# Feed-forward weights gridded in the first group, tokens rounded on ScalarE, and new queue orders, in an attention and FP4 feed-forward kernel

## Chip, cores and metric

The kernel runs on one core of one Trainium2 chip. The metric is the device time of one execution in microseconds (us); times compared are medians of several executions. The profile is one execution, taken by the hardware profiler. Engines are called as the profile does: PE is TensorE (matmul), PEld its weight load, DVE is VectorE, ACT is ScalarE, POOL is GpSimd, SP is the sync engine, which issues all DMAs.

## What is computed

```python
def reference(x, wq, wk, wv, wo, weight, bias):       # x [1, 1024, 512]
    x = x + layernorm(attention(layernorm(x)))        # 32 heads, 8 key/value heads of 128, rotary, causal
    x = x + layernorm(ffn(layernorm(x)))

def ffn(x):                                           # weight [512, 512]
    w_q = nearest_grid(w / scale) * scale             # scale: max |w| of each group of 128, over 6
    x = clip(x, -3, 3)
    x_q = nearest_grid(x / s) * s                     # s: max |x| of each token, over 6
    return x_q @ w_q.T + bias
```

The grid is that of FP4: 0, 0.5, 1, 1.5, 2, 3, 4, 6 and their negatives. Everything else is float32.

## The kernel before

The 1024 tokens are eight tiles of 128. The eight key/value heads are eight rounds, each with its four query heads. Every float32 matrix is held as a high part (rounded to the matmul's format, a copy by ScalarE) and a low part (the rest, a subtraction), and each product is three matmuls. Per round: project queries, keys and values (P0 to P5, L580), rotate them (DVE L986 to L990, POOL L859), split them (ACT L741, DVE L1001), scores in 24 units (S0 to S23, PE L603 to L605), row maxima (DVE L1012), exponentials (ACT L756), transposes of 32 x 32 blocks (DVE L1017) that four DMAs place (D0 to D23, L475), probabilities split (E, ACT L766, POOL L864), 36 blocks of probabilities times values (O0 to O35, PE L617 to L619), their sum scaled by the inverse row sums (DVE L1033, after a save I and a load J through DRAM, L481 and L487), split (ACT L772, POOL L869), projected out (W0 to W7, PE L632) and added to y_acc (DVE L1039).

The order on each engine is not found at run time: ORDERS (L78) writes it out for six queues (the four engines with arithmetic, POOL, and the DMA queue on SP), in three parts. "first" is layer norm of x and the first round's projections and early scores; "body" is a loop of seven turns, in which the rest of one round stands beside the projections and early scores of the next (marked '); "last" is the rest of the eighth round beside the feed-forward part. Each queue works through its list and waits on semaphores. PSUM has three two-bank slots for N, P, S, X, G and H in the order in which PE uses them, one bank for W and one for O.

Feed-forward part, all in "last": w0 loads the weight (L489), Z0 (L1042) finds the 16 group scales, Y0 to Y3 (L1066) put a tile of 128 rows on the grid on DVE: divide, round to multiples of 0.5, 1 and 2 by adding and subtracting a large number (L1057), clamp (L1060 to L1064), combine and multiply by the scale. X0 to X3 transpose and split them. Per token tile: a, b (statistics, normalise and residual of attention), c, d (statistics, normalise into the one buffer `tokens`), then `grid_tokens` (L1091) on DVE: maximum, inverse, multiply, three roundings, three clamps; G (transposes of the parts on PE that also sum them), H (product), e and f (scale, bias, statistics, normalise, residual, L887), s (store). `dve_step` counts DVE's own instructions that a later one waits for.

Of the kernel before, what the change touches and what calls it, by code (L numbers as in the profile page):

```python
# [14 lines left out]
P = 128  # L15
SEQ, DIM = 1024, 512
# [3 lines left out]
KT = DIM // P  # L20
# [59 lines left out]
        N0' N1' N2' N3' N4' N5' P0' N6' P1' N7' P2' U0' P3' S0' P4' S1' S2' S3' S4' S5' P5' S6' U1' S7' O0'  # L80
        O1' O2' S8' S9' S10'""",
    ("TensorE", "body"): """
        W0 O3 O4 O5 S11 W1 S12 O6 S13 O7 O8 W2 O9 S14 S15 S16 O10 O11 S17 W3 O12 S18 O13 O14 S19 P0' S20 O15
        O16 S21 O17 S22 O18 O19 O20 S23 P1' O21 O22 W4 O23 O24 P2' O25 O26 O27 P3' O28 S0' O29 U0' O30 O31
        W5 P4' S1' O32 O33 S2' W6 S3' O34 O35 S4' S5' P5' W7 S6' U1' O0' S7' O1' O2' S8' S9' S10'""",
    ("TensorE", "last"): """
        W0 S11 O3 S12 O4 O5 W1 O6 S13 O7 O8 S14 O9 X0 W2 S15 S16 S17 O10 S18 S19 W3 X1 O11 O12 O13 O14 O15
        S20 S21 S22 S23 X2 O16 O17 O18 W4 O19 O20 O21 O22 O23 O24 O25 G0 X3 W5 O26 O27 G1 O28 O29 H0 G2 O30
        O31 W6 O32 G3 O33 O34 O35 H1 W7 H2 G4 H3 H4 G5 G6 H5 H6 G7 H7""",
    ("ScalarE", "first"): """  # L90
        K0' K1' N0' K2' N1' N2' K3' N3' L0' N4' N5' N6' N7' C0' L1' U0' C1' V0' C2' S0' C3' S1' S2' S3' L2'
        C4' L3' S4' E0' S5' U1' E1' E2' V1' C5' S6' O0' S7' E3'""",
    ("ScalarE", "body"): """
        E4 E5 S8 S9 O1 E6 S10 E7 E8 K0' O2 S11 E9 K1' S12 S13 E10 E11 O3 S14 E12 E13 E14 S15 K2' K3' S16 S17
        S18 E15 E16 S19 E17 E18 O4 E19 E20 S20 S21 E21 E22 E23 S22 E24 E25 E26 C0' E27 S23 O5 C1' C2' E28
        E29 E30 U0' E31 V0' E32 E33 O6 C3' E34 S0' E35 S1' S2' S3' O7 E0' S4' S5' C4' E1' E2' U1' L0' L1'
        C5' V1' S6' O0' L2' S7' L3' E3'""",
    ("ScalarE", "last"): """
        E4 E5 S8 S9 O1 O2 S10 E6 E7 E8 E9 S11 S12 X0 S13 b0 S14 E10 E11 O3 S15 S16 S17 E12 E13 E14 X1 S18
        E15 S19 E16 O4 b1 E17 E18 S20 S21 E19 E20 S22 E21 b2 E22 b3 X2 d0 E23 E24 E25 S23 d1 E26 O5 E27 E28  # L100
        E29 E30 X3 b4 d2 G0 E31 O6 G1 E32 d3 E33 E34 b5 E35 d4 b6 O7 d5 G2 f0 G3 b7 f1 G4 f2 d6 G5 d7 f3 f4
        G6 G7 f5 f6 f7""",
# [123 lines left out]
def sandwich_kernel(nc, x, wq, wk, wv, wo, ffn_w, ffn_b, cos, sin, causal, eye, out):  # L226
    in_first, in_body, in_last = plan()
    ctx = ExitStack()
    with ctx:
# [209 lines left out]
        def _(sp):  # L439
# [65 lines left out]
            def run(part, g):  # L505
                for kind, n, nxt in STAGES["DMA", part]:
# [24 lines left out]
                    elif kind == "l":  # L531
                        load_late()
                    elif kind == "s":
                        store(n)
# [664 lines left out]
```

## Time and profile before

| | us |
|---|---|
| median of 3 runs | 1094.75 |
| lowest and highest | 1093.15, 1094.89 |
| the profiled execution | 1095.76 |
| its span, first to last instruction | 1094.0 |
| busy: PE, DVE, POOL, ACT | 946.9, 827.4, 727.3, 528.9 |

Times in all rows are microseconds from the start of the span. Busy time is summed over instructions of an engine; matmuls overlap a little, so PE's is an upper figure. A row of the timeline gives start, duration, engine, line of the kernel, operation, tile written <- tiles read, shapes, and in brackets the idle time before it and what ended it. SPq is the issue of DMAs by SP; a row there covers several issues, and a placement of one unit is four.

### The profile page before, as it was taken

The page shows a single profiled execution, that of the slowest core. Times are in us where ns is not written, and L with a number is a line of the kernel's source. Part 1 is how long each engine was busy: PE and PEld are TensorE (multiplying, and loading weights), DVE is VectorE, ACT ScalarE, POOL GpSimd, SP SyncE. Part 2 cuts the span into 40 slices and gives each one's busy share as a digit, 9 for nine tenths or more (in the row PEclk, how much of TensorE's full clock was granted, in tenths as well). Part 3 has the DMA queues.
Part 4 walks back from the last instruction along what each step waited for, and adds up shares of the span by engine and source line. Part 5 has one row for each costly group of instructions (what it writes and reads, how often), then busy time and mean ns, then how long its engine had stood idle before and what let it go on. Part 6 is the DMA issues. An engine that isn't in the chain of part 4 may idle for free.

```text
span 1094.0 us, 16508 instructions
## 1 busy us (share of the span) xinstructions
PE 946.9 (87%) x4272; PEld 767.7 (70%) x4272; DVE 827.4 (76%) x1343; ACT 528.9 (48%) x1053; POOL 727.3 (66%) x574
## 2 busy tenths in 40 slices
PE   3979999889988999889988998899988998766664
PEld 2767778677776778777867777777867787644553
DVE  6785777767686777767786777687776778999996
ACT  3155544654455635554365445554455536244432
POOL 5447676766767675867667676777576776446775
PEclk8999899889999999899999999999999998888997
DMA  6026641655336641565156533664166524633201
GB/s 197 20 58 171 160 106 32 153 146 131 70 93 175 147 101 43 155 166 130 31 126 172 140 75 76 159 174 99 38 158 154 128 55 106 210 92 97 59 10 67
DMA packets 152521, 122.51 MB, mean 112 GB/s; under 512 B 33584, under 2 KB 132144, under 8 KB 152496
## 3 DMA queue, kind: packets, MB, share of 16 engines
q1 hardware_dynamic: 152496, 122.23, 44.0%
q8 instruction: 10, 0.16, 0.1%
q14 instruction: 15, 0.12, 0.0%
HBM read 44.43 MB, written 2.23 MB: 43 GB/s over the span
## 4 chain that ended last, share of the span: by engine, by line
issue 26%; POOL 25%; DVE 14%; PE 14%; SPq 9%; DMA 6%; ACT 3%; POOLq 1%; DVEq 0%; ACTq 0%
POOL pT L864 13%; SPq L475 8%; PE ps_s L580 7%; POOL rope_a L859 4%; POOL oT_lo L869 3%; DMA inv_b<-inverses 3%; DMA pT<-prob 3%; POOL wqkv_lo L848 2%; DVE prob L1017 2%; DVE ps_s L1012 2%; DVE rounded L1057 2%; PE ps_r L632 2%; ACT prob L756 2%; PE ps_o L617 1%; PE ps_o L619 1%
## 5 line engine op out<-in xcount | busy, mean ns | idle before, releaser
L864 POOL TENSOR_TENSOR pT<-pT,pT_hi 128x512 fp32r<-128x512 f32 x288 | 381.7, 1341 | 219.3 <-ACT pT_hi L766 219.2
L756 ACT ACTIVATE prob<-ps_s,neg_max 128x128 f32<-128x128 f32 (+7 forms) x256 | 188.6, 739 | 160.8 <-DMA pT<-prob 85.4
L766 ACT CAST pT_hi<-pT 128x512 fp32r<-128x512 f32 x288 | 168.4, 617 | 166.3 <-PE ps_o L619 130.4
L1017 DVE STREAM_TRANSPOSE prob<-prob 128x768 f32<-128x768 f32 (+4 forms) x192 | 184.8, 969 | 72.0 <-ACT prob L756 70.3
L1012 DVE CUSTOM_DVE_ANT_0 ps_s<-ps_s,mask_b 128x128 f32<-128x128 f32 (+7 forms) x256 | 189.2, 770 | 30.2 <-PE ps_s L605 29.0
L617 PE MATMUL ps_o<-pT_hi,v_hi 128*128 128x512 f32 x288 | 126.2, 438 | 75.6 <-DVE o_sb L1033 60.6
L603 PE MATMUL ps_s<-kT_hi,qT_hi 128*128 128x512 f32 (+3 forms) x384 | 138.8, 361 | 18.0 <-DVE rope_b L990 8.1
L604 PE MATMUL ps_s<-kT_lo,qT_hi 128*128 128x512 f32 (+3 forms) x384 | 136.1, 354 | 0.0
L605 PE MATMUL ps_s<-kT_hi,qT_lo 128*128 128x512 f32 (+3 forms) x384 | 135.4, 353 | 0.0
L859 POOL TENSOR_TENSOR rope_a<-rope_a,rope_b 128x1024 f32<-128x1024 f32 (+1 forms) x48 | 106.6, 2221 | 41.3 <-DVE rope_b L990 41.3
L617 PEld LDWEIGHTS ps_o<-pT_hi,v_hi 128*128 128x128 f32 x288 | 57.6, 200 | 97.8 <-issue 39.9
L580 PE MATMUL ps_s<-xT_hi,wqkv_hi 128*128 128x512 f32 x384 | 122.4, 400 | 0.7 <-DVE xT_lo L964 0.7
L580 PE MATMUL ps_s<-xT_hi,wqkv_lo 128*128 128x512 f32 x384 | 121.6, 398 | 0.0
L580 PE MATMUL ps_s<-xT_lo,wqkv_hi 128*128 128x512 f32 x384 | 121.6, 398 | 0.0
L619 PE MATMUL ps_o<-pT,v_hi 128*128 128x512 f32 x288 | 120.9, 420 | 0.0
L1033 DVE TENSOR_TENSOR o_sb<-ps_o,inv_b 128x512 f32<-128x512 f32 x64 | 67.7, 1058 | 69.9 <-DMA inv_b<-inverses 69.8
L618 PE MATMUL ps_o<-pT_hi,v_lo 128*128 128x512 f32 x288 | 119.7, 416 | 0.0
L869 POOL TENSOR_TENSOR oT_lo<-o_sb,oT_hi 128x512 fp32r<-128x512 f32 x64 | 83.3, 1301 | 53.4 <-ACT oT_hi L772 53.2
L632 PE MATMUL ps_r<-wo_hi,oT_hi 128*128 128x512 f32 x256 | 101.8, 397 | 6.1 <-POOL oT_lo L869 3.9
L603 PEld LDWEIGHTS ps_s<-kT_hi,qT_hi 128*128 128x128 f32 x384 | 76.7, 200 | 38.5 <-DVE rope_b L990 11.6
L632 PE MATMUL ps_r<-wo_lo,oT_hi 128*128 128x512 f32 x256 | 100.7, 393 | 0.0
L632 PE MATMUL ps_r<-wo_hi,oT_lo 128*128 128x512 f32 x256 | 100.4, 392 | 0.0
(95 smaller groups left out, 1588.5 us busy)
## 6 DMA issues: line engine op xcount, KB each, us to landing
pT<-prob SPq DMA_DIRECT2D x192, 128.0 KB, 2.7
pT<-prob SPq DMA_DIRECT2D x192, 96.0 KB, 2.4
inv_b<-inverses SPq DMA_DIRECT2D x64, 256.0 KB, 3.5
pT<-prob SPq DMA_DIRECT2D x128, 112.0 KB, 2.5
pT<-prob SPq DMA_DIRECT2D x128, 80.0 KB, 2.2
stage<-in_L_attn_wq_dram SPq DMA_DIRECT2D x32, 256.0 KB, 3.0
stage<-in_L_attn_wo_dram SPq DMA_DIRECT2D x64, 128.0 KB, 2.8
pT<-prob SPq DMA_DIRECT2D x64, 64.0 KB, 2.1
```

Source lines behind the costliest of these rows:

```text
L580: last = nc.tensor.matmul(ps_s[:, s, i * BANK:(i + 1) * BANK], b[:, kt, head * P:(head + 1) * P], a[:, kt, columns], start=m == 0, stop=m ...
L603: nc.tensor.matmul(to, qT_hi[:, h, q_rows], kT_hi[:, c0:c1], start=True, stop=False)
L604: nc.tensor.matmul(to, qT_hi[:, h, q_rows], kT_lo[:, c0:c1], start=False, stop=False)
L605: last = nc.tensor.matmul(to, qT_lo[:, h, q_rows], kT_hi[:, c0:c1], start=False, stop=True)
L617: nc.tensor.matmul(to, v_hi[:, j, :], hi, start=j == 0, stop=False)
L632: last = nc.tensor.matmul(ps_r[:, s, :], a[:, head], b[:, h, :], start=n == 1, stop=n == 3 * REP)
L756: nc.scalar.activation(to[:, i], src, ACT.Exp, bias=neg_max[:, c:c + 1], scale=-1.0, accum_out=row_sum[:, c:c + 1]).then_inc(exp_done, 1)
L766: nc.scalar.copy(by_quad(pT_hi[:, b % HI_BUFS, :]), pT_block(b).bitcast(F32)).then_inc(pT_hi_done, 1)
L859: nc.gpsimd.tensor_tensor(a, a, rope_b[:, 0:width], ALU.add).then_inc(rope_sum, 1)
L864: nc.gpsimd.tensor_tensor(block, block.bitcast(F32), by_quad(pT_hi[:, b % HI_BUFS, :]).bitcast(F32), ALU.subtract).then_inc(pT_lo_done, 1)
L1012: nc.vector.tensor_tensor_reduce(scores, scores, mask_b[:, SEQ - width:SEQ], -1.0, 3.0e38, ALU.add, ALU.min, neg_max[:, c:c + 1]).then_inc ...
L1017: nc.vector.transpose(prob_unit(u), prob_unit(u)).then_inc(prob_turned, 1)
```

## The change

The weight is loaded at the start into the first half of y_acc, which nobody uses before the first round's end; DVE finds the scales and grids the four tiles in place in the order of "first", with the second half of y_acc as room; SP saves the result to DRAM (`q0`) and POOL clears y_acc only after that. In "last" the gridded weight is loaded whole (`y0`) and transposed. A token tile is now: scale on DVE (`d`), three roundings on ScalarE (`r`, each an activation that adds the large number and one that subtracts it, writing bfloat16), clamps on DVE (`g`). All orders are new.

```diff
             def load_weight():
-                sp.wait_ge(qkT_lo_done, upto(PAIRS, KV_HEADS - 1, PAIRS))
-                sp.wait_ge(v_transposed, upto(2, KV_HEADS - 1, 2))
-                sp.dma_start(w_whole[:, :, :], ffn_w.rearrange("(r p) i -> p r i", p=P)).then_inc(w_whole_loaded, 16)
+                sp.dma_start(w_early, ffn_w.rearrange("(r p) i -> p r i", p=P)).then_inc(w_whole_loaded, 16)
+            def save_weight():
+                sp.wait_ge(w_quant_done, 4)
+                sp.dma_start(ffn_grid.rearrange("(r p) i -> p r i", p=P), w_early).then_inc(w_saved, 16)
+            def load_grid_weight():
+                held(w_saved, 16)
+                held(qkT_lo_done, upto(PAIRS, KV_HEADS - 1, PAIRS))
+                sp.wait_ge(v_transposed, upto(2, KV_HEADS - 1, 2))
+                sp.dma_start(w_quant[:, :, :], ffn_grid.rearrange("(r p) i -> p r i", p=P)).then_inc(w_loaded, 16)
...
+            def round_tokens(t):
+                if t == 0:
+                    act.wait_ge(magic_set, 2 * len(ROUND))
+                    act.wait_ge(proj_done, upto(PAIRS, KV_HEADS - 1, PAIRS))
+                act.wait_ge(grid_scaled, t + 1)
+                if t:
+                    act.wait_ge(xgT_done, t)
+                def lift(i, to):
+                    nc.scalar.activation(to, tokens[:, :], ACT.Identity, bias=magic[:, i:i + 1],
+                                         scale=tok_inv[:, t % 2:t % 2 + 1]).then_inc(token_lifted, 1)
+                def drop(i, src):
+                    act.wait_ge(token_lifted, 3 * t + i + 1)
+                    nc.scalar.activation(rounded[:, i, :], src, ACT.Identity, bias=magic[:, 3 + i:4 + i]).then_inc(token_rounded, 1)
+                lift(0, lifted[:, :])
+                drop(0, lifted[:, :])
+                act.wait_ge(token_rounded, 3 * t + 1)
+                lift(1, lifted[:, :])
+                act.wait_ge(token_lifted, 3 * t + 2)
+                lift(2, tokens[:, :])
+                drop(1, lifted[:, :])
+                drop(2, tokens[:, :])
...
                     elif kind == "M":
+                        pool.wait_ge(w_saved, 16)
                         nc.gpsimd.memset(y_acc[:, :, :], 0.0).then_inc(memory_set, 1)
...
-            def grid_tokens(t):
+            def scale_tokens(t):
...
-                chained(nc.vector.tensor_scalar(tokens[:, :], tokens[:, :], inv, GRID_MAX, ALU.mult, ALU.mult))
+                chained(nc.vector.reciprocal(inv, top))
+                nc.vector.tensor_scalar(inv, inv, GRID_MAX, None, ALU.mult).then_inc(grid_scaled, 1)
+            def grid_tokens(t):
                 if t:
                     dve.wait_ge(xgT_done, t)
-                low, high = grid_parts(tokens[:, :])
+                low, high = clamp_parts(rounded, clamped, lambda i: dve.wait_ge(token_rounded, 3 * t + i + 1))
```

`quantised_weight` does the same operations as before, in y_acc. Of the new orders, those that the next sections speak of:

```
TensorE body:  O3 O4 O5 W0 S11 S12 S13 W1 O6 O7 O8 S14 S15 S16 O9 W2 O10 O11 O12 S17 W3 S18 ... P4' W7 S5' S6' O0' S7' P5' O1' U1' O2' S8' S9' S10'
TensorE first: N0' ... N6' P0' P1' N7' P2' P3' U0' S0' S1' S2' S3' S4' P4' S5' O0' S6' S7' P5' U1' O1' O2' S8' S9' S10'
TensorE last:  ... O15 O16 O17 X0 O18 X1 O19 G0 W4 ... O33 O34 O35 H2 G4 H3 W7 H4 G5 G6 H5 H6 G7 H7
VectorE first: ... B5' Z0' N2' N3' N4' B6' Y0' B7' P0' N5' N6' Y1' P1' N7' C0' P2' C1' C2' V0' P3' S0' S1' S2' D0' R0' D1' S3' S4' Y2' D2' D3' D4' P4' R1' Y3' S5' S6' S7' C3' D5' D6' O0' P5' D7' C4' C5' V1' R2' R3' S8'
VectorE body:  O1 S9 S10 ... S7' O0' D6' D7' P5' W7 C4' C5' R3' V1' S8'
ScalarE last:  ... E34 G2 E35 r4 f0 d5 b6 G3 O7 f1 r5 G4 d6 f2 f3 b7 r6 d7 G5 r7 G6 f4 f5 G7 f6 f7
GpSimd first:  ... L2' P4' E1' E2' M0' P5' L3' O0' E3'
DMA first:     x0' x1' e0' m0' x2' x3' K0' w0' K1' K2' K3' L0' c0' n0' L1' I0' D0' D1' L2' D2' I1' L3' D3' q0' J0' D4' ...
DMA body:      K0' K1' I3 J2 D8 D9 D10 D11 J3 ... D0' D1' D2' I0' D3' D4' J0' I1' L2' L3' D5' I2' J1' D6' D7'
DMA last:      l0 J2 I3 D8 D9 D10 J3 I4 D11 D12 D13 J4 y0 D14 ...
```

## Rows read from the trace of the kernel before

**Rows 1.** Busy us by stage: window, length, PE, PEld, DVE, ACT, POOL, clock, DMA, GB/s.

```profile
0.00:87.00 87.00, 60.86 (x260) 49.38 (x261) 66.93 (x110) 31.79 (x67) 44.32 (x42) 0.90 0.32 95
87.00:209.50 122.50, 112.52 (x502) 91.83 (x501) 86.80 (x136) 61.52 (x126) 82.01 (x58) 0.94 0.47 116
...
451.00:570.00 119.00, 110.17 (x502) 90.09 (x500) 87.13 (x138) 62.36 (x126) 83.44 (x59) 0.99 0.48 118
...
930.00:1094.00 164.00, 105.04 (x515) 79.98 (x514) 146.06 (x267) 60.96 (x103) 100.20 (x128) 0.86 0.31 89
```

**Rows 2.** The same view of the weight stretches, Z0, then Y0 to Y3.

```profile
935.14:938.80 3.66, 3.66 (x19) 3.01 (x18) 3.42 (x7) 0.00 (x0) 0.41 (x1) 1.00 0.77 233
939.77:950.27 10.50, 5.45 (x18) 3.84 (x16) 10.26 (x14) 3.57 (x7) 6.87 (x5) 0.84 0.73 250
966.32:971.70 5.38, 3.67 (x18) 2.96 (x17) 5.14 (x15) 3.11 (x6) 0.33 (x1) 1.00 0.31 77
974.59:981.93 7.34, 1.50 (x6) 0.59 (x4) 7.10 (x14) 1.78 (x4) 4.24 (x6) 0.79 0.50 116
998.74:1007.86 9.12, 3.31 (x14) 2.08 (x12) 8.88 (x14) 3.01 (x5) 7.75 (x9) 0.90 0.13 27
```

**Rows 3.** Groups by line, VectorE, last stage: count, busy us, mean ns, idle before.

```profile
L1057 DVE TENSOR_SCALAR rounded<-tokens 128x512 bf16<-128x512 f32 x36 | 22.8, 690 | 0.4
L1100 DVE TENSOR_SCALAR tokens<-tokens,tok_inv 128x512 f32<-128x512 f32 x8 | 5.0, 627 | 0.0
```

**Rows 4.** Timeline of VectorE: one clamp in Y0 and in Y2.

```profile
943.99 1.50 DVE L1062 TENSOR_SCALAR clamped<-rounded 128x1024 bf16<-128x1024 bf16 x1
...
977.69 0.41 DVE L1062 TENSOR_SCALAR clamped<-rounded 128x1024 bf16<-128x1024 bf16 x1
```

**Rows 5.** Timeline of TensorE, one round: start, duration, and waits in brackets.

```profile
463.73 0.39 PE L632 MATMUL ps_r<-wo_hi,oT_hi 128*128 128x512 f32 x1
...
466.49 0.39 PE L617 MATMUL ps_o<-pT_hi,v_hi 128*128 128x512 f32 x1
...
474.01 0.79 PE L617 MATMUL ps_o<-pT_hi,v_hi 128*128 128x512 f32 x1 [3.35 <-DVE o_sb L1033]
...
563.91 0.49 PE L617 MATMUL ps_o<-pT_hi,v_hi 128*128 128x512 f32 x1 [2.98 <-DVE o_sb L1033]
...
566.45 0.44 PE L603 MATMUL ps_s<-kT_hi,qT_hi 128*128 128x384 f32 x1 [0.89 <-DVE kT_lo L1001]
```

**Rows 6.** Timeline of SP's queue, same round: loads of inverse sums.

```profile
468.93 0.44 SPq L487 DMA_DIRECT2D inv_b<-inverses  x1
...
559.31 0.43 SPq L487 DMA_DIRECT2D inv_b<-inverses  x1
```

**Rows 7.** Timeline of the first group: a normalisation beside GpSimd's clearing.

```profile
26.07 4.96 DVE L943 TENSOR_SCALAR x_sb<-x_sb,mean_var,rstd 128x512 f32<-128x512 f32 x1 [0.45 <-POOL rstd L841]
...
27.23 3.52 POOL L904 MEMSET y_acc<- 128x4096 f32 x1
```

**Rows 8.** Chain that ended last: the weight's load today.

```profile
929.24 5.88 DMA w_whole<-in_L_ffn_weight_dram
```

**Rows 9.** Timeline after a round's last projection: rotation, sum, last key half.

```profile
554.38 0.68 DVE L986 TENSOR_TENSOR rope_a<-ps_s,cos_t 128x512 f32<-128x512 f32 x1
...
556.75 2.27 POOL L859 TENSOR_TENSOR rope_a<-rope_a,rope_b 128x512 f32<-128x512 f32 x1
...
564.96 1.44 DVE L1001 TENSOR_TENSOR kT_lo<-rope_a,kT_hi 128x512 fp32r<-128x512 f32 x1
```

**Rows 10.** Groups by line, ScalarE, last stage.

```profile
L766 ACT CAST pT_hi<-pT 128x512 fp32r<-128x512 f32 x31 | 18.4, 615 | 19.6 <-PE ps_o L619 13.4 <-DMA pT<-prob 6.0
...
L784 ACT ACTIVATE tokens<-y_acc,ln_bias,rstd 128x512 f32<-128x512 f32 x8 | 6.5, 811 | 19.5 <-DVE rounded L1064 11.8 <-DVE w_quant L1081 5.0 <-issue 2.7
```

**Rows 11.** Timeline of ScalarE: last tile, b7 and d7.

```profile
1061.21 0.82 ACT L784 ACTIVATE y_acc<-y_acc,ln_bias,rstd 128x512 f32<-128x512 f32 x1 [1.77 <-POOL ln_bias L874]
...
1073.49 0.81 ACT L784 ACTIVATE tokens<-y_acc,ln_bias,rstd 128x512 f32<-128x512 f32 x1 [5.24 <-DVE rounded L1064]
```

More of the change, by code:

```diff
@@ L369, in sandwich_kernel @@
         clamped_done = sem("clamped_done")
+        magic_set = sem("magic_set")
+        grid_scaled = sem("grid_scaled")
+        token_lifted = sem("token_lifted")
+        token_rounded = sem("token_rounded")
         xgT_done = sem("xgT_done")
@@ L530, in run @@
                         load_weight()
+                    elif kind == "q":
+                        save_weight()
+                    elif kind == "y":
+                        load_grid_weight()
                     elif kind == "l":
@@ L915, in _ @@
             nc.gpsimd.memset(minus_half[:, :], -0.5).then_inc(memory_set, 1)
+            for i, big in enumerate(ROUND):
+                nc.gpsimd.memset(magic[:, i:i + 1], big).then_inc(magic_set, 1)
+                nc.gpsimd.memset(magic[:, 3 + i:4 + i], -big).then_inc(magic_set, 1)
             pool.wait_ge(memory_set, 1)
@@ L1053, in weight_scale, with clamp_parts @@
                 chained(nc.vector.reciprocal(w_inv[:, :], w_inv[:, :]))
-            def grid_parts(src):
-                made = [counted(nc.vector.tensor_scalar(rounded[:, i, :], src, big, -big, ALU.add, ALU.add))
-                        for i, big in enumerate(ROUND)]
-                dve.wait_ge(dve_step, made[1])
+            def clamp_parts(rounded, clamped, ready):
+                ready(1)
                 low = counted(nc.vector.tensor_scalar(clamped[:, 0:2, :], rounded[:, 0:2, :], 2.0, -2.0, ALU.min, ALU.max))
-                dve.wait_ge(dve_step, made[2])
+                ready(2)
                 middle = counted(nc.vector.tensor_scalar(clamped[:, 2:4, :], rounded[:, 1:3, :], 4.0, -4.0, ALU.min, ALU.max))
@@ L1066, in quantised_weight @@
             def quantised_weight(r):
[L1067 to L1068 removed]
                 def grouped(one):
                     return one[:, r * KT:(r + 1) * KT].rearrange("p (k i) -> p k i", i=1).to_broadcast([P, KT, P])
[L1073 to L1082 removed]
+                row = w_early[:, r, :]
+                by_group = row.rearrange("p (k i) -> p k i", k=KT)
+                chained(nc.vector.tensor_tensor(by_group, by_group, grouped(w_inv), ALU.mult))
+                made = [counted(nc.vector.tensor_scalar(w_rounded[:, i, :], row, big, -big, ALU.add, ALU.add))
+                        for i, big in enumerate(ROUND)]
+                low, high = clamp_parts(w_rounded, w_clamped, lambda i: dve.wait_ge(dve_step, made[i]))
+                chained(high)
+                chained(nc.vector.tensor_tensor(w_levels, w_clamped[:, 0, :], w_clamped[:, 1, :], ALU.subtract))
+                chained(nc.vector.tensor_tensor(w_levels, w_levels, w_clamped[:, 2, :], ALU.add))
+                chained(nc.vector.tensor_tensor(w_levels, w_levels, w_clamped[:, 3, :], ALU.subtract))
+                chained(nc.vector.tensor_tensor(w_levels, w_levels, w_rounded[:, 2, :], ALU.add))
+                nc.vector.tensor_tensor(by_group, w_levels.rearrange("p (k i) -> p k i", k=KT), grouped(w_scale),
                                         ALU.mult).then_inc(w_quant_done, 1)
```

126 lines of the change are left out of this document (62 added, 64 removed).

## The prediction, made before the changed kernel was built or run

> **What bounds the kernel now.** I first cut the span where TensorE begins a new round and read each engine's busy time per stage [rows 1]: a first group of 87 us, seven rounds of 119 to 122.5 us (two of them stand; all seven take 930.0 - 87.0 = 843 us, 120.4 each), a last stage of 164 us. The three have different limits. In a round TensorE is busy 110 to 113 us of 119 to 122.5; the next engine, VectorE, has 87. In the last stage TensorE is busy 105 us of 164, GpSimd 100, ScalarE 61, but VectorE 146: there VectorE is the bound. In the first group VectorE is busy 67 us of 87 and TensorE 61.
>
> Second, what VectorE does in the last stage. Finding the weight scales and putting four weight tiles on the grid takes five stretches that sum to 36.0 us, 34.8 of them busy [rows 2]; a tile took 10.5, 5.4, 7.3 and 9.1 us. The difference goes with GpSimd: 6.9 us busy inside the slowest, 0.3 inside the fastest. One and the same clamp took 1.50 us with GpSimd at work and 0.41 without [rows 4]. Beside the weights stands the rounding of eight token tiles: 36 roundings at 0.69 us, 24 of them for tokens, and eight multiplications at 0.63 [rows 3].
>
> Third, what TensorE waits for in a round [rows 5]: 3.35 us for the scaling of query tile 3's output, 2.98 us for that of tile 0, 0.89 us for the last key half. The scalings themselves wait for the load of the inverse sums, which the DMA queue issues at 468.93 and 559.31 [rows 6], each time behind two units of eight placements. After the longest wait a matmul takes 0.79 us where one of the same form before it took 0.39, so a wait costs more than its length; in the rounds granted a clock of 0.94 to 0.96 the round is longer than in those at 0.99 [rows 1].
>
> **The change part by part.** *Last stage.* Removed from VectorE: 36 us of weight work, and 24 x 0.69 + 8 x 0.63 = 21.6 us of token work (a multiplication of one column that comes instead is neglected). That leaves 146 - 34.8 - 21.6 = 90 us busy. Added to ScalarE: per token tile three lifts at 0.81 us, the price of the same Identity with scale and bias, and three drops between 0.62 (a cast) and 0.81 [rows 10]; I take 0.70 for the bf16 output, so 4.5 us, 4.75 with the four waits for its own results, 38 us for eight. ScalarE then has 61 + 38 = 99 us, GpSimd 100, TensorE 105, VectorE 90: no engine is a bound near 164, and the end is set by a chain. I follow it on ScalarE's queue, as everything passes there. Ahead of the last normalisation of an attention tile (b7) stand the 61 us less what follows it (six activations and three casts, 6.6 us) plus six token tiles at 4.75: 83 us. From b7 the end is 32.8 us away today (1094.0 - 1061.2) [rows 11], 12.3 of them up to d7, which waits for VectorE's previous token tile; with scaling, residual, statistics and the roots alone this is about 6, and the token tile itself goes from 6 us on VectorE to 1.25 + 4.75 + 1.5 over two engines, so 28. The floor is 83 + 28 = 111 us. Walking the written order by hand with these durations, ScalarE waits some 16 us before b7: for the exponentials' placements, for the first token scale behind a queue of row maxima and transposes, and for the output tile 7. That makes 127; with GpSimd's slowing of the clamps I take 131, a gain of 33 us. Bounds: 111 to 117 (gain 47) if ScalarE hardly waits; 142 (gain 22) if the clamps of all tiles take their slow 1.5 us and the tokens run one after another at 11 us a tile. The new load of the gridded weight carries as much as today's weight load, 5.88 us [rows 8], and today's stands on the chain; it now has much of the attention to hide behind, as the first of its transposes is placed after the third block of tile 5; but queued behind it on SP are the placements from unit 14 on, and behind the late load of x, which is now first in its stage, an inverse and the placements from unit 8 on. Both are among the 16 us of waits.
>
> One sentence of the Trainium skill speaks against this half: "ScalarE: Activation LUTs", section "Rules for kernel authors", says that additions and the like belong on VectorE, not on ScalarE. The rows agree on the price: two activations (1.5 us) against one VectorE operation of 0.69 [rows 3, 10]. "Perfetto Trace Analysis", section "Optimizing Scalar/DVE Operations", allows the move where VectorE is saturated, and 146 of 164 us is that. What it would do if ScalarE then binds is rival C.
>
> *First group.* VectorE gains the 36 us (bounds: four tiles all at 5.4 give 25, all at 10.5 give 46), a load and a save of the same bytes as the 5.88 us load [rows 8], and GpSimd's clearing of the accumulator now waits for the save. What it gives back: today the clearing (3.52 us) stretches one normalisation to 4.96 us [rows 7], against 0.5 for the others, 4.5 us; it is moved late, where it stands ahead of the last rotary sum. Of VectorE's idle 87 - 67 = 20 us some 7 are waits for x at the start that nothing fills; by the new order the scales and the first weight tile fall under the first projection, the second under the second, and fill about 11. The third and fourth stand ahead of the rotations that free the banks for the last projections, so TensorE waits there with VectorE. Sum: 36 - 4.5 - 11 = 20 us; I take 19, because GpSimd has little to do at two of the four tiles. Bounds 8 (25 us of work) to 34 (46 of work, and 4 more for the save, next). The load (some 4 us at the start) lies behind x and the first projection weight and is wanted only when all eight tiles' statistics are through. The save (between 5 and 9 us after the fourth tile) has VectorE's ten or so microseconds of row maxima, transposes and scaling ahead of the last rotation as cover; queued behind the waiting DMA queue are an inverse load and the placements from unit 4 on, and behind the waiting GpSimd the last rotary sum and wo_lo. If the cover is gone it costs up to 4 us. "SBUF — State Buffer" of the Trainium skill, section "SBUF: two separate sides", says that VectorE's fast modes and GpSimd exclude each other for whole instructions; the two prices of one clamp agree [rows 4], and by that rule the four tiles cost 22 us where GpSimd is idle and 42 where it is not, which with the 3.7 us for the scales are the two bounds above.
>
> *The rounds.* No work is added. In the new queue order the save of inverse 3 is issued before the first placements and its load some 12 us after the round's begin instead of 18 [rows 6], and TensorE has an output projection (12 matmuls, 2.8 us from 463.73 to 466.49 [rows 5]) between the last block of tile 3 and the first of tile 4: the 3.35 goes. The load for tile 0 is issued ahead of unit 5, and the block that needs it stands behind the last projection (5.7 us): the 2.98 goes. Against that the last projection now stands close to the scores that need its keys. From its end run a rotation (0.68 + 0.69 + 0.68), a sum of 1.3 us (2.27 beside VectorE), a cast of 0.6 and a subtraction of 0.7 to 1.44 [rows 9]: 4.7 to 6.5 us; the cover is three small items, 2.0 us, where it was 12 (from 554.2 to 566.45 [rows 5]). So a wait of 3 to 4.5 us stands where 0.89 stood. Net: 3.35 + 2.98 + 0.89 - 3.75 = 3.5 us a round, and a little more for one slow restart less: 3.7, 26 us over seven rounds. Upper bound 5.4 a round (38 us) if that wait hides too; at the other end a loss of 1 us a round (+7), since some ten handoffs of the new order have under 0.5 us to spare.
>
> **Sum.** +19 - 26 - 33 = -40 us: a span of 1054.0 against 1094.0. The profiled execution took 1095.76, 1.0 above the median of 1094.75, so the time forecast is 1094.75 - 40 = 1055.
>
> **The rivals.** *A: the rounds give nothing.* The new waits equal the old; TensorE's 110 us a round and the fact that the old waits sit at single transfers speak against it, the thin margins for it. 1055 + 26 = 1081.
> *B: slower.* In every round VectorE reaches the last rotation late: it stands behind the transposes of units 6 and 7, which wait for exponentials, which wait for placements. Then the wait for the keys is not 3.75 us but 10 or more. First group and last stage together give 14 us, so it decides from 2 us a round worse than today; at 3 worse the time is 1095 + 19 - 33 + 21 = 1102. For it: the cover of 2.0 us; against it: by my walk the transposes end 0.6 us before the projection does.
> *C: ScalarE takes VectorE's place in the last stage.* One buffer holds the tokens; a tile is normalised, scaled, rounded in six activations, clamped and transposed before the next may be rounded. At 13 us a tile eight take 104 us, plus 25 before the first and some 18 after the last: 147, a gain of 17 instead of 33. 1071.
> *D: better on two sides.* The first group gains 7 us on the forecast (weight tiles undisturbed by GpSimd), the rounds reach their upper bound: 1055 - 7 - 12 = 1036.
>
> **How the numbers follow.** Forecast with D 0.56 (1036 to 1070), C 0.13, A 0.17, B 0.10, no visible change 0.04 (the gains cancel between A and B). About 0.2% (2 us) is what a measurement can tell from no change. Faster 0.86, same 0.04, slower 0.10. The range reaches from a little under D to the cases beyond A: 1033 to 1092; B is left out.
>
> **What would show it.** After: in the last stage VectorE under 95 us busy, ScalarE near 100, 125 to 140 us long; the first group 99 to 118 us with TensorE waiting on rotations around the third and fourth weight tile; rounds of 115 to 119 us with no wait for output scalings and one of 3 to 4.5 us for the last keys. Wrong if the rounds are longer than 121, if a tile's six activations take over 6 us, or if the last rotary sum waits for the clearing.

## The result and the profile after

The changed kernel takes 1030.12 us (median of 4 runs, 1027.44 to 1030.83) against 1094.82 for the kernel before in the same comparison: a ratio of 0.940, 95% interval 0.937 to 0.943. The forecast was 1055 us with a range from 1033: the direction was right, the time lies 3 us below the range. The profiled execution took 1027.44 us, its span is 1025.6.

Busy time by stage, as in [rows 1], for the first group, the first and fourth rounds, and the last stage:

```profile
0.00:110.00 110.00, 67.53 (x260) 53.90 (x261) 94.86 (x166) 32.11 (x68) 47.02 (x49) 0.86 0.36 105
110.00:225.10 115.10, 109.21 (x502) 91.14 (x502) 88.37 (x140) 62.15 (x127) 83.40 (x59) 0.97 0.51 128
450.80:563.50 112.70, 108.44 (x503) 91.17 (x502) 88.03 (x140) 62.08 (x126) 83.00 (x58) 0.97 0.50 126
901.20:1025.60 124.40, 96.07 (x514) 72.87 (x513) 92.86 (x186) 93.73 (x151) 93.32 (x125) 0.94 0.36 100
```

| stage | before | after | change | forecast |
|---|---|---|---|---|
| first group | 87 | 110 | +23 | +19 |
| seven rounds | 843 | 791 | -52 | -26 |
| last stage | 164 | 124.4 | -39.6 | -33 |

All engines of the last stage are now busy 93 to 96 us of 124; VectorE had 146 of 164. In the rounds VectorE, ScalarE and GpSimd are busy for as long as before; TensorE, with the same matmuls, for 108 to 109 us instead of 110 to 113, and the rounds are 7.4 us shorter (113.0 in the mean, 120.4 before).

The rounding on ScalarE, groups of the last stage by line (count, busy us, mean ns, idle before); compare [rows 3, 10]:

```profile
L822 ACT ACTIVATE lifted<-tokens,magic,tok_inv 128x512 f32<-128x512 f32 x16 | 13.0, 813 | 2.4 <-PE ps_s L674 1.9 <-DVE tok_inv L1152 0.3
L827 ACT ACTIVATE rounded<-lifted,magic 128x512 bf16<-128x512 f32 x16 | 11.4, 714 | 0.3
L822 ACT ACTIVATE tokens<-tokens,magic,tok_inv 128x512 f32<-128x512 f32 x8 | 6.5, 816 | 0.3
L827 ACT ACTIVATE rounded<-tokens,magic 128x512 bf16<-128x512 f32 x8 | 5.7, 707 | 0.0
```

A lift costs 0.81 us and a drop 0.71, as priced (0.81, 0.70).

The end of a round, all engines, start and duration (compare [rows 5, 9]): the last rotation, the accumulation of W7 (L1096), C4 and C5 (L1058) on VectorE, the sum and wo_lo on GpSimd, and TensorE's wait.

```profile
552.45 0.69 DVE L1043 TENSOR_TENSOR rope_a<-ps_s,cos_t 128x512 f32<-128x512 f32 x1 [0.52 <-PE ps_s L605]
...
554.58 0.69 DVE L1096 TENSOR_TENSOR y_acc<-ps_r,y_acc 128x512 f32<-128x512 f32 x1
554.63 1.26 POOL L912 TENSOR_TENSOR rope_a<-rope_a,rope_b 128x512 f32<-128x512 f32 x1 [0.96 <-DVE rope_b L1047]
555.18 1.78 DVE L1058 TENSOR_TENSOR qT_lo<-rope_a,qT_hi 128x1024 fp32r<-128x1024 f32 x1
555.85 2.25 POOL L905 TENSOR_TENSOR wo_lo<-stage,wo_hi 128x512 fp32r<-128x512 f32 x1
555.92 0.62 ACT L767 CAST kT_hi<-rope_a 128x512 fp32r<-128x512 f32 x1 [1.33 <-POOL rope_a L912]
...
556.89 1.75 DVE L1058 TENSOR_TENSOR kT_lo<-rope_a,kT_hi 128x512 fp32r<-128x512 f32 x1
...
558.70 0.69 PE L628 MATMUL ps_s<-kT_hi,qT_hi 128*128 128x384 f32 x1 [4.25 <-DVE kT_lo L1058]
559.18 0.52 PE L629 MATMUL ps_s<-kT_lo,qT_hi 128*128 128x384 f32 x1
559.50 0.52 PE L630 MATMUL ps_s<-kT_hi,qT_lo 128*128 128x384 f32 x1
```

The two long waits for output scalings of [rows 5] are gone; one wait of 4.25 us for the last keys stands in every round. Behind it a matmul of 384 columns starts every 0.32 us, where the same unit takes 0.17 in a stretch without a wait (below).

After the first 8 us, in which TensorE has no input, its longest wait in the first group is new and lies behind the third and fourth weight tile; GpSimd's clearing (compare [rows 7]) is out of the way before the last rotary sum. TensorE's timeline:

```profile
91.75 1.22 PE L605 MATMUL ps_s<-xT_hi,wqkv_hi 128*128 128x512 f32 x2 [7.12 <-ACT prob L782]
```

GpSimd's queue in the same stretch:

```profile
95.72 3.52 POOL L958 MEMSET y_acc<- 128x4096 f32 x1
101.51 1.27 POOL L912 TENSOR_TENSOR rope_a<-rope_a,rope_b 128x512 f32<-128x512 f32 x1 [2.27 <-DVE rope_b L1047]
```

### The profile page after: what moved, and what is told of

It is laid out like the page before. It is cut to its first block, busy times and chain, and to the rows that moved or that the text cites. A ratio compares the mean times of both kernels' runs of the same rounds, so it can differ in the third digit from the quotient of the medians.

```text
span 1025.6 us, 16546 instructions
## 1 busy us (share of the span) xinstructions
PE 923.1 (90%) x4272; PEld 764.0 (74%) x4272; DVE 804.1 (78%) x1319; ACT 560.6 (55%) x1101; POOL 721.5 (70%) x580
## 4 chain that ended last, share of the span: by engine, by line
PE 73%; DVE 12%; POOL 4%; SPq 3%; issue 3%; DMA 2%; ACT 1%; DVEq 0%; POOLq 0%; ACTq 0%
PE ps_s L605 25%; PE ps_r L657 14%; PE ps_s L628 6%; PE ps_s L630 6%; PE ps_s L629 6%; PE ps_o L642 5%; PE ps_o L644 5%; PE ps_o L643 5%; SPq L488 3%; POOL pT L917 1%; DVE kT_lo L1058 1%; DVE qT_lo L1058 1%; DVE rope_b L1046 1%; DVE rope_b L1047 1%; DVE prob L1074 1%
## 5 line engine op out<-in xcount | busy, mean ns | idle before, releaser
L792 ACT CAST pT_hi<-pT 128x512 fp32r<-128x512 f32 x288 | 172.3, 618 | 101.7 <-PE ps_o L644 73.2
L1074 DVE STREAM_TRANSPOSE prob<-prob 128x768 f32<-128x768 f32 (+4 forms) x192 | 182.2, 965 | 42.5 <-ACT prob L782 41.6
L630 PE MATMUL ps_s<-kT_hi,qT_lo 128*128 128x512 f32 (+3 forms) x384 | 139.0, 362 | 0.0
L629 PE MATMUL ps_s<-kT_lo,qT_hi 128*128 128x512 f32 (+3 forms) x384 | 138.8, 362 | 0.0
L912 POOL TENSOR_TENSOR rope_a<-rope_a,rope_b 128x1024 f32<-128x1024 f32 (+1 forms) x48 | 98.2, 2046 | 34.9 <-DVE rope_b L1047 34.9
L642 PE MATMUL ps_o<-pT_hi,v_hi 128*128 128x512 f32 x288 | 116.5, 404 | 7.0 <-POOL pT L917 6.6
L605 PE MATMUL ps_s<-xT_lo,wqkv_hi 128*128 128x512 f32 x384 | 119.5, 393 | 0.0
L644 PE MATMUL ps_o<-pT,v_hi 128*128 128x512 f32 x288 | 114.0, 396 | 0.0
L643 PE MATMUL ps_o<-pT_hi,v_lo 128*128 128x512 f32 x288 | 112.7, 391 | 0.0
L605 PEld LDWEIGHTS ps_s<-xT_hi,wqkv_hi 128*128 128x128 f32 x384 | 73.1, 192 | 29.5 <-ACT prob L782 7.8
L1043 DVE TENSOR_TENSOR rope_a<-ps_s,cos_t 128x1024 f32<-128x1024 f32 (+1 forms) x48 | 50.0, 1041 | 53.6 <-PE ps_s L605 52.9
```

Of the source, the lines that this page charges most:

```text
L605: last = nc.tensor.matmul(ps_s[:, s, i * BANK:(i + 1) * BANK], b[:, kt, head * P:(head + 1) * P], a[:, kt, columns], start=m == 0, stop=m ...
L629: nc.tensor.matmul(to, qT_hi[:, h, q_rows], kT_lo[:, c0:c1], start=False, stop=False)
L630: last = nc.tensor.matmul(to, qT_lo[:, h, q_rows], kT_hi[:, c0:c1], start=False, stop=True)
L642: nc.tensor.matmul(to, v_hi[:, j, :], hi, start=j == 0, stop=False)
L644: nc.tensor.matmul(to, v_hi[:, j, :], lo, start=False, stop=j == t).then_inc(pv_done, 1)
L792: nc.scalar.copy(by_quad(pT_hi[:, b % HI_BUFS, :]), pT_block(b).bitcast(F32)).then_inc(pT_hi_done, 1)
```

## The experiments

Stages are cut where TensorE begins the round. "A round" is the mean of the seven. Since the kernel before was at 1094.8 to 1099.4 us in the groups of runs, kernels of different groups are compared by their ratio to it.

**Where the rounds' gain comes from: e1, e2.** e1 is the kernel before with the new ORDERS "body" and a "first" without the weight steps:

```diff
-    ("TensorE", "body"): W0 O3 O4 O5 S11 W1 ... W7 S6' U1' O0' S7' O1' O2' S8' S9' S10'
+    ("TensorE", "body"): O3 O4 O5 W0 S11 S12 ... O0' S7' P5' O1' U1' O2' S8' S9' S10'
```

> The kernel before with the changed kernel's orders for the seven rounds alone. Its functions and tiles are those of before; the first group takes the changed order without the weight steps, the last stage takes the order of before less the steps that the new round has already done. Theory A (the rounds' gain is the new order: waits for the output scalings and the slow restarts after them are gone): a round takes 113 to 115 us instead of 120.4, so the rounds give 37 to 50 us, the first group stays near 87 and the last stage near 164, and the kernel takes 1045 to 1057 us. Rival B (the prediction's own size, 3.7 us a round, holds for the order, and the rest of the measured gain comes from elsewhere): a round takes 116 to 117 us and the kernel 1066 to 1072.

Measured: ratio 0.972 (0.970 to 0.974), 1065.09 us. First group 101.6 us, a round 114.1, last stage 162.6. So the order alone gives 6.3 us a round, as theory A had it; the total came 8 us over its bound, because the new first group takes 14.7 us more even without any weight work. Split by TensorE's items (second to seventh round), a round's waits fell from 8.7 to 4.25 us, its 36 value blocks from 27.6 to 25.75 us, and nothing else in sum by over 0.15.

The first group of e1 by busy time:

```profile
0.00:101.60 101.60, 68.03 (x259) 54.30 (x260) 63.68 (x112) 31.88 (x68) 45.79 (x43) 0.88 0.33 94
```

About half of its 14.7 us are the same matmuls taking longer (TensorE is busy 68.03 us where it was 60.86 [rows 1], at a granted clock of 0.88 instead of 0.90); the other half are longer waits of TensorE. Which step of the order makes them was not tried.

e2 is the complement, the changed kernel with the old rounds.

> The changed kernel with the round order of before: weights put on their grid in the first group, tokens rounded by ScalarE in the last stage, and the seven rounds in the order of before (the steps that the new round does ahead of its end stand at the start of the last stage again). Theory A: a round takes 118.5 to 120.5 us again, the first group 108 to 112 and the last stage 123 to 128, so the kernel takes 1068 to 1082 us. Rival B (the rounds are quicker for another reason than their order): a round takes 116 to 117 us and the kernel 1048 to 1058.

Measured: 0.994 (0.992 to 0.996), 1091.19 us; a round 121.2, longer than in the kernel before and than either theory had it. VectorE stood still at each of the loop's six turns, waiting for nothing that the profile shows:

```profile
472.04 1.22 DVE L1074 STREAM_TRANSPOSE prob<-prob 128x1024 f32<-128x1024 f32 x1
477.75 0.83 DVE L1069 CUSTOM_DVE_ANT_0 ps_s<-ps_s,mask_b 128x640 f32<-128x640 f32 x1 [4.50 <-issue]
```

**An address: e3, e4.** After the change the projections' matmuls (same operands, same shapes) followed each other every 227 ns, before every 233. The new 24-byte tile shifts what is allocated behind it by 32 bytes a partition, the normalised tokens too; the projections' weights are allocated ahead of it and stay.

```diff
         tok_inv = sb("tok_inv", [P, 2])
+        pad = sb("pad", [P, 6])        # e3, in the kernel before
         magic = sb("magic", [P, 6])
+        pad = sb("pad", [P, 8])        # e4, in the changed kernel
```

> The kernel before with one unused tile of 24 bytes a partition, put where the changed kernel has its constants for the rounding, and nothing else. It shifts every tile behind it by 32 bytes a partition, among them the normalised tokens from which the projections read (their address modulo 64 goes from 32 to 0, as in the changed kernel). Theory C (the projections are quicker after the change because of that address: their matmuls follow each other every 227 ns instead of 234): the projections of a group take about 0.9 us less, and the kernel 6 to 9 us less, near 1087. Rival D (the projections are quicker because other engines are busy at other times): no change beyond 0.2%, near 1094.5.

> The changed kernel with one unused tile of 32 bytes a partition behind the constants for the rounding, so that the tiles behind it stand at an address of 32 modulo 64 again, as in the kernel before. Theory C (address): the projections' matmuls follow each other every 234 ns again, and the kernel takes 6 to 9 us more than the changed one, 1036 to 1040 us. Rival D: no change, 1028 to 1031 us.

Instructions of the projection's line, duration in ns as least/median/most, in the kernel before, then in e3:

```profile
L580 PE MATMUL ps_s<-xT_lo,wqkv_hi x120: 395/396/397, 486.3 to 756.8; 128*128 128x512 f32 x120
```
```profile
L581 PE MATMUL ps_s<-xT_lo,wqkv_hi x128: 389/389/398, 481.4 to 759.7; 128*128 128x512 f32 x128
```

In the changed kernel, then in e4:

```profile
L605 PE MATMUL ps_s<-xT_lo,wqkv_hi x128: 389/389/395, 480.8 to 746.7; 128*128 128x512 f32 x128
```
```profile
L606 PE MATMUL ps_s<-xT_lo,wqkv_hi x128: 393/395/397, 483.7 to 752.3; 128*128 128x512 f32 x128
```

The address of the tokens it is, in both directions. e4's rounds take 799.1 us against 791.2, 1.1 more each, of which the projections are 0.9; its ratio is 0.945 (0.943 to 0.947) against 0.940, and as the two intervals meet at 0.943 it is the rounds that tell the kernels apart. e3: 0.996 (0.995 to 0.998), less than expected; its rounds took 6.1 us less, its last stage 4.5 more, and why that is was not tried.

**The last stage: e5, e12.** e5 has the weights gridded early, but the tokens on VectorE and the old order of the last stage; e12 has the tokens on VectorE in the new order.

```diff
                         if n:                                   # e12; e5: the same work in the functions of before
-                            act.wait_ge(token_rounded, 3 * n)
+                            act.wait_ge(clamped_done, n)
...
-                nc.vector.tensor_scalar(inv, inv, GRID_MAX, None, ALU.mult).then_inc(grid_scaled, 1)
+                chained(nc.vector.tensor_scalar(tokens[:, :], tokens[:, :], inv, GRID_MAX, ALU.mult, ALU.mult))
...
+                made = [counted(nc.vector.tensor_scalar(rounded[:, i, :], tokens[:, :], big, -big, ALU.add, ALU.add))
+                        for i, big in enumerate(ROUND)]
```

> The changed kernel with the token rounding back on VectorE and the last stage in the order of before, less the weight steps and less what the new round has already done. First group and rounds are those of the changed kernel (110 and 791 us; the last stage there takes 124.4). So only the weight work is gone from the last stage of before (164 us). Theory A (the weights alone give what they took on VectorE, 36 us of 164, and the move of the tokens with its order the rest): VectorE is busy 108 to 113 us, the last stage takes 126 to 134 us, and the kernel 2 to 10 us more than the changed one. Theory B (the tokens are worth as much as their busy time, since VectorE stays the bound): 140 us or more, 16 us more than the changed one. Rival C (ScalarE's tokens bring nothing): 120 to 125 us, no change.

> The changed kernel with the token rounding on VectorE again, but in the new orders: VectorE divides a tile in place with its scale and rounds it (three operations of 0.7 us) directly ahead of its clamps; ScalarE's rounding steps are left out and its next tile waits for the clamps. With the old order of the last stage the same move took the last stage from 124 to 152 us (e5). Theory A (that was the token work: with it on VectorE the chain of a tile runs through one queue, in which it stands behind row maxima and transposes): 140 us or more again. Rival B (that was the old order of the last stage, which starts the tokens late): 122 to 132 us.

e5: 0.959 (0.956 to 0.963), e12: 0.945 (0.942 to 0.948). The last stages by busy time, e5, then e12:

```profile
903.30:1055.70 152.40, 104.49 (x516) 79.58 (x514) 111.14 (x211) 60.54 (x103) 94.44 (x125) 0.87 0.31 85
```
```profile
900.20:1037.40 137.20, 100.75 (x515) 77.42 (x513) 107.10 (x210) 59.52 (x103) 96.91 (x125) 0.89 0.33 92
```

164, 152, 137, 124 us: the weight work is worth 12 (10 against e1's 162.6, a stage that begins with the same steps done), the new order 15, the move of the tokens to ScalarE 13. Theory A on e5 has the busy time right (111 us) and the stage wrong (126 to 134); theory B has the stage (140 or more) but not the reason, as VectorE is busy 111 us of 152 and so not the bound. The old order starts the first token tile 63 us into the stage, the new one 15; in the new order e12 lies between its two theories.

**The first group: e6, e9.** e6 also puts the weight tiles' rounding on ScalarE.

```diff
-    VectorE first: ... B6' Y0' B7' P0' N5' N6' Y1' P1' ...
+    VectorE first: ... B6' Q0' B7' P0' N5' N6' Y0' Q1' P1' ...   # Q divides, Y clamps and combines
-    ScalarE first: ... N6' C0' N7' C1' ... S4' S5' ...
+    ScalarE first: ... N6' y0' C0' y1' N7' C1' ... S4' y2' y3' S5' ...   # y: three lifts, three drops
```

> The changed kernel with the twelve roundings of the weight tiles, too, on ScalarE as two activations each (24 activations of 0.6 to 0.8 us, in stretches of the first group where ScalarE is idle); VectorE divides a tile one step earlier and clamps and combines it later. Theory A (the first group is bound by VectorE, busy 95 of 110 us, so what leaves it shortens it): VectorE is busy 8 us less, the first group takes 101 to 105 us and the kernel 5 to 9 us less than the changed one. Rival B (the first group is held up by its handoffs: the grid steps now wait for ScalarE instead): 108 to 112 us, no change beyond 2 us.

Measured: 0.961 (0.959 to 0.963), 1056.36 us. The first group takes 114.8 us though VectorE is busy 3 us less in it (91.95): rival B and worse. And each round took 117, with VectorE at rest at six loop turns, for example here, and TensorE behind it:

```profile
465.64 1.05 DVE L1115 TENSOR_TENSOR o_sb<-ps_o,inv_b 128x512 f32<-128x512 f32 x1 [4.03 <-issue]
...
466.82 0.79 PE L645 MATMUL ps_o<-pT_hi,v_hi 128*128 128x512 f32 x1 [3.10 <-DVE o_sb L1115]
```

The DMA queues show what else came in that time. One round of e6, then one of the changed kernel:

```profile
q1 hardware_dynamic: 18496, 14.18, 49.3%
q14 instruction: 5, 0.04, 0.1%
```
```profile
q1 hardware_dynamic: 18496, 14.18, 49.9%
```

Five packets of instructions come in this round of e6 (and in one of e2), none in one of the changed kernel or of before; over the whole run that queue has 45 packets in e6 and e2, and 15 or 16 in every other kernel here. VectorE's loop has 272 instructions, 273 in the old order of the rounds; it begins at instruction 198 of its program in e6, 205 in e2, 210 after, 149 before and 154 in e1. The Trainium skill says why that can matter ("Runtime: NRT & Kernel Launch", section "Instruction fetch mechanics"): instructions come in blocks of 256, two fit, and a taken branch to a block that is no longer there stalls. Which of these kernels stall agrees with that if some 46 to 50 further instructions stand ahead of those counted, so that the loop reaches into a third block in e6 and e2 alone; no run shows whether they do. e9 and e10 test the place itself, by moving the loop's begin and nothing else.

**The loop's place: e9, e10.**

```diff
+            for _ in range(12):              # e9 = e6 with this; e10 = e2 with five
+                dve.sem_inc(dve_turns, 1)
             dve.sem_inc(rope_mul, PAIRS)
```

> The kernel with the weight roundings on ScalarE (e6), with twelve semaphore increments put at the very start of VectorE's program, which nobody waits for. In e6 VectorE stood still for 2.4 to 4.0 us at six of the loop's turns, with nothing to wait for, and a round took 116 to 118 us instead of 113; VectorE had 12 instructions fewer ahead of its loop than the changed kernel (the loop begins at its instruction 198 instead of 210). Theory A (the stall hangs on where the loop lies in VectorE's program: with 272 instructions it touches three blocks of 256 when it begins a few instructions ahead of a block's edge): with the loop at 210 again the stall is gone, a round takes 112.5 to 113.5 us, and the kernel 25 to 30 us less than e6, 1026 to 1033. Rival B (the stall comes from the longer ScalarE program or from the other end of the first group): rounds stay at 116 to 118. For the first group, 114.8 us in e6 though VectorE is busy 3 us less there: the same.

> The kernel with the round order of before (e2), with five semaphore increments at the start of VectorE's program, so that its loop begins at instruction 210 instead of 205. In e2 VectorE stood still 3.9 to 4.6 us at each of the loop's turns, which the kernel before (loop at 149) does not. Theory A (position of the loop): no such stall, and the rounds take what the order of before costs with the changed addresses: 118.5 to 119.8 us each (120.4 before, less 1.0 for the projections), the kernel 10 to 20 us less than e2. Rival B: the stall stays, 121 us a round.

Theory A in both. e9: 0.938 (0.935 to 0.941), a round 112.6; e10: 0.986 (0.982 to 0.989), a round 119.5, by the ratios 9.5 us below e2 where 10 to 20 were expected; no rest at the turns in either. The place of the loop is shown as the cause, the blocks are not. So the old order on the changed kernel's addresses costs 119.5 against 113.0, 6.5 a round, which agrees with e1's 6.3. e9 also says that ScalarE's rounding of the weights gains nothing: first group 115.2.

**The wait for the keys and the slow matmuls behind it: e7, e8, e11, e13.**

```diff
+                if u == FIRST_LONG and nxt:                     # e7, ahead of S8's wait
+                    for _ in range(16):
+                        nc.tensor.matmul(ps_s[:, s, 0:BANK], qT_hi[:, 0, 0:P], kT_hi[:, 0:BANK], start=True, stop=True)
-    VectorE body: ... P5' W7 C4' C5' R3' ...
+    VectorE body: ... P5' C4' C5' W7 R3' ...                    # e8
```

> The changed kernel with 16 extra matmuls (512 columns, result overwritten) in each round ahead of the wait for the last keys, so that TensorE works through most of its 4.25 us of waiting. Theory A (matmuls are slow after a wait because TensorE stood idle and its granted clock fell): the three score units behind the wait take 3.3 us instead of 4.6, a round 1.0 to 1.5 us less, the kernel 7 to 11 us less than the changed one. Rival B (they are slow because VectorE and GpSimd load the memories in just that stretch): the same times for them, no change. A loss of 1 us a round or more would mean that the extra matmuls outlast the wait.

> The changed kernel with one step of VectorE's round moved: the accumulation of the last output tile (W7, 0.7 us) now behind the two key subtractions (C4, C5) instead of ahead of them. Theory A (the wait for the last keys is VectorE's queue): C4 starts 0.7 us earlier, the wait shrinks from 4.25 to between 2.9 and 3.6 us, and the kernel takes 5 to 10 us less. Rival B (C5 waits for GpSimd's sum and ScalarE's cast in any case, which end 0.3 us before it starts today): the wait shrinks by 0.3 us or less, and the kernel by 2 us or less.

e7: 0.930 (0.928 to 0.932), 1022.29 us. The extra matmuls, the rest of the wait and the unit behind it:

```profile
552.14 3.80 PE L622 MATMUL ps_s<-kT_hi,qT_hi 128*128 128x512 f32 x16
556.62 0.44 PE L631 MATMUL ps_s<-kT_hi,qT_hi 128*128 128x384 f32 x1 [0.68 <-DVE kT_lo L1061]
556.90 0.33 PE L632 MATMUL ps_s<-kT_lo,qT_hi 128*128 128x384 f32 x1
557.07 0.34 PE L633 MATMUL ps_s<-kT_hi,qT_lo 128*128 128x384 f32 x1
```

The stretch behind the wait by windows (the clock stands third from the end), changed kernel, then e7:

```profile
558.70:563.40 4.70, 4.70 (x18) 4.70 (x19) 3.15 (x6) 0.88 (x2) 3.56 (x3) 0.52 0.53 150
```
```profile
556.60:560.10 3.50, 3.05 (x19) 2.85 (x20) 2.76 (x6) 0.89 (x2) 3.50 (x3) 1.00 0.66 189
```

The same 18 matmuls at 0.52 of full speed (the 1.2 of its two levels of 1.2 and 2.4 GHz) after 4.25 us of rest, and at 1.00 after 3.8 us of work and 0.7 of rest, with VectorE and GpSimd busy for a larger share beside them. All seven rounds, changed kernel, then e7:

```profile
110.00:901.20 791.20, 759.54 (x3502) 637.24 (x3502) 616.33 (x968) 434.81 (x882) 581.13 (x407) 0.97 0.50 127
```
```profile
110.40:894.90 784.50, 774.73 (x3612) 644.96 (x3612) 614.78 (x967) 433.62 (x882) 582.71 (x408) 1.00 0.51 128
```

Theory A: the 18 matmuls take 2.9 us in the mean of the rounds instead of 4.7, and a round takes 112.1 instead of 113.0 us, from the second on 111.6. So of 1.7 us about 1 reaches the round; the first value block behind S10 now waits 0.44 us for a scaling.

e8: 0.935 (0.933 to 0.938), the wait is 4.31 us: rival B. The end of a round in e8, GpSimd's sum and C5:

```profile
556.34 2.30 POOL L912 TENSOR_TENSOR rope_a<-rope_a,rope_b 128x512 f32<-128x512 f32 x1 [0.98 <-DVE rope_b L1047]
559.32 1.09 DVE L1058 TENSOR_TENSOR kT_lo<-rope_a,kT_hi 128x512 fp32r<-128x512 f32 x1 [1.80 <-ACT kT_hi L767]
```

C5 cannot start before GpSimd's sum and ScalarE's cast are through, and with C4 beside it the sum takes 2.30 us where it took 1.26: C4 starts earlier, and C5 waits for it.

e11 moves the last projection ahead of S7, with ten extra matmuls.

```diff
-    TensorE body: ... O0' S7' P5' O1' U1' O2' S8' ...
+    TensorE body: ... O0' P5' S7' O1' U1' O2' S8' ...
```

> The changed kernel with a round in which the last projection (P5) stands ahead of the score unit S7 on TensorE instead of behind it, so that 1.4 us of useful matmuls stand in the wait for the last keys; VectorE takes S7's maxima behind the last rotation, C4 ahead of it, and the transposes of that unit behind the keys; ScalarE's exponentials of S7 follow the keys' cast. Ten extra matmuls whose result is overwritten stand in what is left of the wait. Theory A (the wait is a fixed chain from the end of P5 to the last key, so what stands in it is free): a round takes 110 to 111 us, 1.4 less than with 16 extra matmuls alone (111.5), and the kernel 1010 to 1016 us. Rival B (the unit S7 that comes later holds up the blocks of tile 3 of the next round): the gain is given back, 111.5 to 114 us a round.

Rival B and worse: 0.953 (0.950 to 0.955), a round 115.1 where it said 111.5 to 114; a new wait of 2.1 us stands behind W1, ahead of the first block of tile 3, whose last probabilities come later. e13 puts matmuls into the wait that nobody else's order depends on:

```diff
+                    for v in (u, u + 1):      # S8, S9: columns 0 to 384, three matmuls each
+                        nc.tensor.matmul(to, q_hi, kT_hi[:, c0:c1], start=True, stop=False)
...
+                    for _ in range(12):       # extra matmuls
```

> The changed kernel with the part of the scores S8 and S9 that needs only the first half of the keys (columns 0 to 384, six matmuls, 1.0 us at the quick rate) ahead of the wait for the last keys, and 12 extra matmuls behind them. The order on every other engine is the changed kernel's. Theory A (the wait is a fixed chain from the end of the last projection to the last key): what is put into it is free, a round takes 1.0 us less than with 16 extra matmuls alone (110.3 to 110.8 us against 111.5), the kernel 1013 to 1019 us where that one takes 1022. Rival B (the time comes back as a wait for exponentials or placements in the next round, as when S7 was moved): 111 to 112 us, no less than with the extra matmuls alone.

e13: 0.928 (0.926 to 0.930), 1016.93 us, a round 111.3, from the second on 110.9. Between the two: of the 1.0 us moved, half comes back as a longer wait of the first block behind S10, for the scaling of tile 1's output, which had grown from 0.4 to 0.95 us. Its interval overlaps that of e7, so which of the two is faster stays open; both beat the changed kernel.

**The slow matmuls in the kernel before: e14.**

```diff
+                    if t == KT:                                  # ahead of O10's wait
+                        pe.wait_ge(y_added, upto(TILES, G, 3))
+                        for _ in range(12):
+                            nc.tensor.matmul(ps_r[:, 0, :], qT_hi[:, 0, 0:P], kT_hi[:, 0:BANK], start=True, stop=True)
                     pe.wait_ge(o_scaled, upto(TILES, G, t - OUT_BANKS + 1))
```

> The kernel before with 12 extra matmuls (512 columns, 2.7 us, into the bank of the output projection, overwritten later) in each round ahead of the longest wait, the 3.4 us in front of the first block of tile 4 (O10). Nothing else is changed. Theory A (the blocks behind an old wait were slow because TensorE had stood idle): O10, O11 and the score unit S17, which take 1.33, 1.27 and 1.68 us, fall to the 0.7, 0.7 and 1.2 that they take without a wait, so a round takes 1.4 to 1.8 us less and the kernel 9 to 14 us less. Rival B (they were slow for what VectorE and GpSimd do beside them): no change, or up to 5 us more where the extra matmuls outlast the wait.

The blocks behind the wait; compare 0.79 in [rows 5]:

```profile
467.68 2.92 PE L615 MATMUL ps_r<-kT_hi,qT_hi 128*128 128x512 f32 x12
471.08 0.49 PE L621 MATMUL ps_o<-pT_hi,v_hi 128*128 128x512 f32 x1 [0.49 <-DVE o_sb L1037]
471.42 0.40 PE L622 MATMUL ps_o<-pT_hi,v_lo 128*128 128x512 f32 x1
471.65 0.40 PE L623 MATMUL ps_o<-pT,v_hi 128*128 128x512 f32 x1
```

They are quick: from S16 to S17 with the wait it takes 7.1 us instead of 9.15. Theory A holds at its place and misses on the kernel, for which it had 9 to 14 us. Of those 2.0 us only 0.7 a round reach the end (838.5 us for the rounds against 843.3; ratio 0.998, 0.996 to 1.000): the units S8 to S10 at the round's end take 0.7 us more, and a wait ahead of O15 is new. In the old order other waits limit the round as well.

## Why the prediction was right, and where it was wrong

**The rounds: the step that failed.** It is the net of the waits, "3.35 + 2.98 + 0.89 - 3.75 = 3.5 us a round, and a little more for one slow restart less: 3.7", with 5.4 as upper bound. Measured are 7.4 a round, in three parts.
- Waits: 8.7 us fell to 4.25, 4.4 less (e1). The step had 3.5. Its new wait (3 to 4.5) was right; on the side of what goes, it took three waits from one round and left out three small ones that also went (0.8, 0.4 and 0.3 us in the mean).
- Slow restarts: 0.2 was priced, 1.9 it was (e1's value blocks). The first section had the row, a matmul of 0.79 us where 0.39 is usual, and said that a wait costs more than its length; the sum then counted half of one matmul's excess. The two blocks O10 and O11 behind the longest wait are 1.2 of the 1.9, and in e14 they and the score unit behind them became quicker by work in the wait alone. For the other blocks the same cause is argued, not shown.
- The address: 1.1 us a round (e4), which no step had. The change adds a tile in front of x_sb and xT_hi, and nobody asked what it shifts.

Together 4.4 + 1.9 + 1.1 = 7.4. The waits that were forecast to go went, which is the mechanism; the size forecast was half, and the address was no part of it. The upper bound was too low by the step's own terms: with the wait for the keys hidden they give 3.35 + 2.98 + 0.89 = 7.2 a round, not 5.4. Rival D and the lower end of the range rest on that 5.4; with 7.2, D would stand at 1024. Rivals A and B fall: the rounds gave more than forecast, and the wait for the keys is 4.25 us, not 10. D's time, 1036, is the nearest, but its first group was to be 7 us shorter than forecast and is 4 longer.

**The first group** was forecast at +19 and came at +23, inside its bounds, but not as worked out. The step added 36 us of VectorE work and took 11 for holes that it fills. e1 shows that 14.7 of the 23 us come with the new order alone, which no term had; in it VectorE is busy 64 of 102 us, and the weight work, 31 us more on VectorE and mostly put into those holes, adds only 8.4. That the sum was near is luck. That the clearing no longer disturbs anything was right.

**The last stage** was forecast at 131 us and took 124.4, inside its bounds. VectorE is busy 92.9 us (90 forecast), ScalarE 93.7 (99), GpSimd 93.3; a token tile on ScalarE takes 4.6 us (4.75). The last attention tile's normalisation b7 starts 95.7 us into the stage, where 83 + 16 = 99 had been walked, and the end is 28.7 us from it (28 forecast); what was not needed are the 4 us added for slow clamps (in six of the eight tiles a clamp took 0.4 us) and 3 of the 16 us of waits. Rival C falls with that. b7:

```profile
996.91 0.81 ACT L810 ACTIVATE y_acc<-y_acc,ln_bias,rstd 128x512 f32<-128x512 f32 x1 [1.16 <-POOL ln_bias L927]
```

The argument for the gain, however, was that VectorE was the bound. e5 takes 35 us from VectorE and gives 10 to 12: the start of the tokens was as much the limit as the busy time. The rule of the Trainium skill that was weighed ("ScalarE: Activation LUTs", section "Rules for kernel authors") would have kept the additions on VectorE. The rows agree on the price, two activations at 1.53 us for one operation of 0.69; e12 says that the move gains 13 us all the same.

## What to carry to other kernels

Price a wait on TensorE with what follows it: here the matmuls behind a rest of 3.4 us took 1.4 us longer (e14), behind one of 4.25 us 1.7 (e7), and cheap work in the wait, even useless, took that away. How much of it reaches the end depends on the next wait: 0.7 and 1 us a round. Compare the parts of an order that you keep fixed as well: a reordered prologue cost 15 us that looked like the price of the new work in it. Look at what a change shifts without meaning to, tile addresses and the place of a loop in its engine's program, before a difference is put down to the edit.

## What the hardware showed that was not expected

- A projection's matmul of 512 columns whose moving operand, the tokens, begins at an address of 32 modulo 64 follows its predecessor after 233 ns, at 0 modulo 64 after 227 (e3, e4); 144 of them a round are 0.9 us.
- VectorE's loop of 272 or 273 instructions stood still for 2.4 to 4.6 us at its turns when it began at instruction 198 or 205, with 30 more packets on an instruction queue over six turns, and not at 149, 154 or 210 (e2, e6 against e9, e10). Twelve idle instructions removed 25 us.
- TensorE's clock was at its lower level for nearly all of the 4.7 us that followed a rest of 4.25 us (0.52 of full speed), and at the upper one through all seven rounds when the rest was filled (e7).
